# Attention: score and projection matmuls issued as two 64-column halves, exponentials awaited per head

**Trace summary.** The page is one execution under the profiler, slowest core; times in us unless marked ns, Lnnn a source line. Parts: engine busy times, 40 slices in busy tenths (PEclk is TensorE's granted clock), DMA queues, the critical chain, the costliest instruction groups (busy, mean ns, idle before and its releaser), DMA issues. The chain is left out here.

```text
span 3949.2 us, 43947 instructions
## 1 busy us (share of the span) xinstructions
PE 2973.8 (75%) x11349; PEld 980.5 (25%) x11349; DVE 2949.1 (75%) x5125; ACT 1634.1 (41%) x2787; POOL 1056.9 (27%) x932
## 2 busy tenths in 40 slices
PE   2544534688888888898886899999999999555352
PEld 1222221122222222222221222222222222233131
DVE  6888984999999999999983766666666665388324
ACT  1422321244444454444453355555555555433110
POOL 4434322111211121122111122122122121055563
PEclk7766766699999999999997799999999999777576
DMA  1400000010010011001100011110110110000235
GB/s 40 161 5 11 5 0 22 27 30 25 25 35 27 25 29 31 27 25 31 32 13 24 26 37 29 33 37 26 37 35 27 37 32 19 5 23 9 63 99 156
DMA packets 138464, 136.71 MB, mean 35 GB/s; under 512 B 40059, under 2 KB 104601, under 8 KB 138176
## 3 DMA queue, kind: packets, MB, share of 16 engines
q1 hardware_dynamic: 127936, 122.28, 11.1%
q0 software_dynamic: 10240, 11.25, 1.0%
HBM read 79.44 MB, written 63.05 MB: 36 GB/s over the span
## 5 line engine op out<-in xcount | busy, mean ns | idle before, releaser
L1049 ACT ACTIVATE s_pt<-s_scoreT 128x512 f32<-128x512 f32 x2048 | 1107.7, 593 | 961.7 <-PE s_scoreT L1125 776.1
L861 DVE TENSOR_REDUCE s_mx<-s_score 128x1 f32<-128x1024 f32 x1024 | 1242.8, 1218 | 317.8 <-PE s_score L1111 313.6
L1131 PE MATMUL s_psV<-s_pt,s_v_aug 128*64 128x512 f32 x4096 | 1119.8, 625 | 0.5
L1111 PE MATMUL s_score<-s_ka,s_qa 96*128 96x512 bf16 x2048 | 642.0, 396 | 156.2 <-DVE s_mx L861 135.6
L1125 PE MATMUL s_scoreT<-s_qa,s_ka 99*128 99x512 bf16 x2048 | 623.8, 386 | 68.3 <-ACT s_pt L1049 68.3
L860 DVE TENSOR_REDUCE s_mn<-s_score 128x1 f32<-128x1024 f32 x528 | 641.0, 1214 | 42.2 <-PE s_score L1111 36.8
L780 POOL TENSOR_TENSOR s_parts<-s_qk,s_parts 64x1024 bf16<-64x1024 f32 x64 | 135.8, 2121 | 1312.0 <-ACT s_parts L1035 1312.0
L1125 PEld LDWEIGHTS s_scoreT<-s_qa,s_ka 99*128 99x128 bf16 x2048 | 137.1, 98 | 731.5 <-ACT s_pt L1049 549.6
L1131 PEld LDWEIGHTS s_psV<-s_pt,s_v_aug 128*64 128x64 f32 x4096 | 203.9, 135 | 439.7 <-issue 412.7
L1111 PEld LDWEIGHTS s_score<-s_ka,s_qa 96*128 96x128 bf16 x2048 | 183.6, 99 | 487.4 <-DVE s_mx L861 282.7
L1030 ACT ACTIVATE s_qk<-s_misc,s_b_qk 64x512 f32<-64x512 f32 x128 | 87.3, 682 | 338.4 <-PE s_misc L1102 338.4
(11 more groups left out here) (240 smaller groups left out, 3105.0 us busy)
## 6 DMA issues: line engine op xcount, KB each, us to landing
parts_dram<-s_parts SPq DMA_DIRECT2D x64, 384.0 KB, 3.5
s_ka<-parts_dram SPq DMA_DIRECT2D x128, 96.0 KB
s_qa<-parts_dram SPq DMA_DIRECT2D x128, 96.0 KB
slot_x<-s_empty SPq DMA_DIRECT2D x16, 516.0 KB, 7.0
s_xe<-slot_x SPq DMA_DIRECT2D x32, 258.0 KB, 2.8
pair_y<-s_empty SPq DMA_DIRECT2D x16, 512.0 KB, 6.9
s_ka<-parts_dram SPq DMA_DIRECT2D x128, 64.0 KB
s_qa<-parts_dram SPq DMA_DIRECT2D x128, 64.0 KB
```

What stands on the lines that cost most here:

```text
L861: dve.tensor_reduce(mx[:, r, i:i + 1], score[:, i % 2, :, :], AX.XY, ALU.max).then_inc(score_free, 1)
L1049: act.activation(pt[:, h, i % 2, :], scoreT[:, h, :], ACT.Exp, scale=SCALE).then_inc(exp_done, 1)
L1111: last = pe.matmul(score[:, i % 2, half, :], qa[r][0:KROWS, h, bass.ts(t, P)], ka[r][0:KROWS, h, bass.ts(half, HALF)], start=True, stop=True)
L1131: last = pe.matmul(psV[h * VW:(h + 1) * VW, :], v_aug[p][:, t, h, :], pt[:, h, i % 2, :], start=(t == 0), stop=(t == TPB - 1))
```

**Timings so far.**

| what | value |
|---|---|
| median of 3 runs | 3953.49 us (3953.35 to 3955.45) |
| the profiled execution's own time, and its span | 3950.96 us, 3949.2 us |
| TensorE matmul / VectorE / ScalarE / GpSimd busy | 75% / 75% / 41% / 27% |
| value products (L1131), whole span | 4096 instructions, mean 625 ns, 1119.8 us covered |
| the same, 2500 to 3000 us | 860 instructions, mean 618 ns, 232.0 us covered |
| plain scores (L1111), whole span | 2048 matmuls, mean 396 ns |
| transposed scores (L1125), whole span | 2048 matmuls, mean 386 ns |
| TensorE idle for exponentials before L1125, 2500 to 3000 us | 15.2 us |
| VectorE idle for scores before L860, 1000 to 2000 us | 11.0 us |
| exponentials (L1049), whole span | 2048 of mean 593 ns |
| maximum (L861) and minimum (L860) over 1024 keys | 1024 of mean 1218 ns, 528 of mean 1214 ns |
| copies by ScalarE (L1030, L1039) | 682 ns, 601 ns mean |

**Task.**

```python
def _attn_level(x, w_qkv, b_qkv):                      # 8 heads of 16 channels, T = 1024
    qkv = (x @ w_qkv + b_qkv).reshape(B, T, 3, H, hd)
    q, k, v = ...
    scores = jnp.einsum('bhtd,bhsd->bhts', q, k) * D ** (-0.5)
    attn = jax.nn.softmax(scores, axis=-1)
    entropy = jnp.mean(-jnp.sum(attn * jnp.log(attn), axis=-1) / max_ent)
    out = jnp.einsum('bhts,bhsd->bhtd', attn, v)
    ...
    return (out, entropy)

def _fractal(x, w_qkv, b_qkv, depth):                  # at most 5 levels
    out, entropy = _attn_level(x, w_qkv, b_qkv)
    if depth < MAX_DEPTH:
        gate = (entropy < ENTROPY_THRESHOLD).astype(x.dtype)
        return out + gate * _fractal(out, w_qkv, b_qkv, depth + 1)
    return out
```

**Change tried.** Each of the three matmuls with 128 stationary columns becomes two with 64 columns, one for each half of the output partitions, with the same moving data. The semaphore is raised by the second half. The wait for exponentials moves from the start of the step into the issue of the transposed scores, where each head waits for its own.

```diff
@@ -562,6 +562,7 @@
 LN_ZERO = LN_LEAST - 1.0
 BEGIN = 1
+TILE = P // 2
@@ -1095,7 +1096,10 @@
                 def project_tm(j, count):
                     pe.wait_ge(misc_free, count + BEGIN)
-                    pe.matmul(misc[:, 0:3 * D], xT[:, bass.ts(j, P)], w_tm[:, :], start=True, stop=True).then_inc(misc_full, 1)
+                    for c in range(2):
+                        last = pe.matmul(misc[c * TILE:(c + 1) * TILE, 0:3 * D], xT[:, bass.ts(2 * j + c, TILE)], w_tm[:, :],
+                                         start=True, stop=True)
+                    last.then_inc(misc_full, 1)
                 def project_qk(p, half, count):
                     pe.wait_ge(misc_free, count + BEGIN)
@@ -1108,8 +1112,9 @@
                     if not first:
                         pe.wait_ge(score_free, count - 1)
                     for half in range(2):
-                        last = pe.matmul(score[:, i % 2, half, :], qa[r][0:KROWS, h, bass.ts(t, P)],
-                                         ka[r][0:KROWS, h, bass.ts(half, HALF)], start=True, stop=True)
+                        for c in range(2):
+                            last = pe.matmul(score[c * TILE:(c + 1) * TILE, i % 2, half, :], qa[r][0:KROWS, h, bass.ts(2 * t + c, TILE)],
+                                             ka[r][0:KROWS, h, bass.ts(half, HALF)], start=True, stop=True)
                     last.then_inc(score_full, 1)
                 def turn_max(count, ready):
@@ -1118,12 +1123,17 @@
                     pe.transpose(misc_bf[0:SPLITS * 2 * TPB, 0:P], mparts[:, :, :].rearrange("p s n -> p (s n)"),
                                  ident_bf[:, :]).then_inc(misc_full, 1)
-                def scores_T(p, i):
+                def scores_T(p, i, done=None):
+
                     th, t = i // TPB, i % TPB
                     for h in range(2):
-                        pe.matmul(scoreT[:, h, :], ka[p][:, h, bass.ts(t, P)], qa[p][:, h, bass.ts(th, HALF)],
-                                  start=True, stop=True).then_inc(scoreT_full, 1)
+                        if done is not None:
+                            pe.wait_ge(exp_done, done * 2 + h + 1 + BEGIN)
+                        for c in range(2):
+                            last = pe.matmul(scoreT[c * TILE:(c + 1) * TILE, h, :], ka[p][:, h, bass.ts(2 * t + c, TILE)],
+                                             qa[p][:, h, bass.ts(th, HALF)], start=True, stop=True)
+                        last.then_inc(scoreT_full, 1)
                 def products(p, i):
                     t = i % TPB
@@ -1139,13 +1149,13 @@
                         last = pe.transpose(misc[:, bass.ts(j, P)], oT[:, th, bass.ts(j, P)], ident[:, :])
                     last.then_inc(misc_full, 1)
-                def first_scores(s, level):
+                def first_scores(s, level, done=None):
                     p = s % PAIRS
                     for h in range(2):
                         pe.wait_ge(qk_in[p][h], fill(level, s) * (16 * N_QK))
                     pe.wait_ge(m_in[p], fill(level, s) * (16 * N_M))
-                    scores_T(p, 0)
+                    scores_T(p, 0, done)
                 def slot(s, level):
                     b, p = divmod(s, PAIRS)
@@ -1153,11 +1163,12 @@
                     r = (p + 2) % PAIRS
                     pe.wait_ge(v_ready, g + 1)
                     for i in range(STEPS):
-                        pe.wait_ge(exp_done, (g * STEPS + i) * 2 + 2 + BEGIN)
                         if i + 1 < STEPS:
-                            scores_T(p, i + 1)
+                            scores_T(p, i + 1, g * STEPS + i)
                         elif s + 1 < SLOTS:
-                            first_scores(s + 1, level)
+                            first_scores(s + 1, level, g * STEPS + i)
+                        else:
+                            pe.wait_ge(exp_done, (g * STEPS + i) * 2 + 2 + BEGIN)
                         if with_unit(s):
                             if i % TPB == 0:
                                 pe.wait_ge(qk_in[r][i // TPB], fill(level, s + 2) * (16 * N_QK))
```

**Predicted.** The prediction took TensorE to bound the second attention level and VectorE's reductions the first. Its terms, 68 + 8 + 12 - 10 = 78 us saved, gave 3876 us, 8 times in 10 between 3825 and 3960.

**After the run.** Faster: a run takes 3.3% less time than it did.

The changed kernel takes 3821.51 us (median of 4, 3816.85 to 3826.47) against 3953.42 us: a ratio of 0.9666, 95% interval 0.9649 to 0.9683, or 132 us less.

The account below looks back on a forecast made before the run.

Parts of the forecast that it names:

- The step's saving: Second level: 0.10 us at each change of tile width, 0.2 us a step, 0.15 after the holdback; 68 us.
- yardstick: Second level: the 64-column projection starts 0.91 us after the value matmuls, the next transposed scores 1.01 us after them.
- the allowance for instructions: Second level: 0.05 us a step held back from the saving for twice the instructions.
- the term as forecast: Second level: 512 steps x 0.88 x 0.15 = 68 us saved by fewer changes of tile width.
- The wait per head: Second level: TensorE idles for exponentials 15.2 us in 500; a third counted as freed, 12 us.
- The charge: Second level: with the faster step ScalarE's 0.6 us copies bind now and then, taking about 10 us back.
- The first level: First executed attention level: reductions hide the width saving; 8 us at most, as VectorE waits for scores 11 us in 1000.
- The strongest way to slower: Both levels: bf16 halves do not overlap, 0.88 us a step less 0.2 saved; 4490 us; slower in any way: 0.15.

**Why the prediction was wrong, and what it had right.**

**The main cause.** TensorE loses 0.10 to 0.13 us each time it goes from matmuls with 128 stationary columns to ones with 64, or back. The kernel before did so about twice in each of the 512 steps of an attention level, around the two 64-column value matmuls. With scores, transposed scores and projections in halves, only the steps with transposes still do: 155 changes a level are left of 1022. With the halves alone, and the wait for both heads' exponentials left as it was, the kernel took 3851.67 us against 3952.21: some 100 of the 132 us. The direction and this mechanism were forecast, and a kernel made to change width four times a step confirmed it from the other side: 4123.15 us against 3953.36.

The Trainium skill's page "TensorEngine Tiling (Array Packing)", section "Tiling Modes", says that a changed tiling mode, unlike a changed tile, drains TensorE. The traces agree with that rule: behind a change the first weight load starts together with its matmul (in the kernel before both at 2607.58 us), and without one it starts 0.22 us ahead (in the changed kernel 2501.13 against 2501.35 us). In the second level of the kernel before, its opening included, this holds for 1031 of the 1032 matmuls behind a change (load and matmul within 0.02 us); for the 713 others that follow a different line's matmul, the load is 0.21 us ahead in the median.

**The step's saving was mis-sized, and this is where the sum failed first.** The prediction took 0.10 us for each of two changes and held 0.05 us back for twice the instructions, 0.15 us a step. The bare step, one without projections or transposes, fell by 0.25 us, from 1.98 to 1.73. Its yardstick for "no change" was a projection, 64 columns wide like the value matmuls, that starts 0.91 us after them. But these value matmuls had themselves come after a change, with nothing loaded ahead; between neighbours of the same width the next group starts after 0.86 us, so each pair of changes also costs 0.05 us inside the value matmuls (1.08 us covered against 1.02). And the allowance for instructions bought nothing: four halves cover 0.60 us, as two whole matmuls did. By the term as forecast, the second level should have fallen 68 us for the widths; with halves alone it fell 91.4 us, although ScalarE's copies already cost it some 10 us there.

**The wait per head was mis-sized, since it was added to the halves rather than combined with them.** Letting each head's transposed scores wait for that head's exponentials alone was put at 12 us, and the shorter step was charged 10 us for ScalarE's copies. With all matmuls whole, the wait per head brought 6 us (3946.11 us against 3952.21). On top of the halves it brought 30 (3851.67 to 3821.51 us by the medians; 22.6 us of it in the second level). The charge was real, but only where TensorE waits for both heads: with the step at 1.73 us a copy of 0.68 us ahead of the exponentials holds the next transposed scores back. Two bare steps and a projection come to 2 x 1.73 + 0.86 = 4.32 us, and with halves alone they took 4.50. For 58 projections a level that is about 10 us, an estimate from these figures and just what was charged. The wait per head lets head 0's matmuls go ahead, which shortens these two steps to 4.29 us and so takes nearly all of the charge away, and it shortens the start of a slot from 3.18 to 2.97 us. In the slower step of before, a copy did not reach TensorE: the steps behind projections took 1.98 us in the median with either wait, as bare steps did.

**The first level** was put at 8 us at most. What ends with it became 13.2 us shorter. VectorE was busy 480.84 us in 500 (477.81 before), so the level was rightly read as bound by its reductions; only the small remainder was short by 5 us. With the halves alone the same stretch became 6.4 us shorter, so the wait per head made the other 6.8 us.

**The strongest way to slower** was that bf16 halves would not overlap and cost 0.88 us a step. They overlap: four halves cover 0.60 us, as two whole matmuls did. So the forecast of 3876 us was too high by 54 us and its lower bound of 3825 us by 3. Most of that is the second level, where the terms gave 68 + 12 - 10 = 70 us and the traces 114.0: two terms, each taken too small.

**What to carry to other kernels.**

Look for 64-column matmuls, which here came in pairs, between 128-column ones, and compare the distance between starts with that of neighbours of one width. Here a loop in one width saved 0.25 us of 1.98, and splitting only part of it saved 13 us (the plain scores alone) or lost 34 us (the transposed scores alone), because a change of width counts by pairs of neighbours and not by matmuls: count the changes in every kind of step before splitting. When a step becomes shorter, look again at waits that were harmless; one that cost 6 us before cost 30 afterwards.

**What the runs showed of the hardware that was not expected.**

- Two bf16 halves of 64 columns with 96 or 99 rows and 512 moving columns, both reading the same moving data, take the time of one whole matmul: groups started 0.43 to 0.44 us apart in either form. Their weight loads took 108 to 109 ns in the median against 98 for the whole ones, and started ahead of their matmuls.
- The full change costs more than the gap shows: the group after it has lost its weight load's head start, and four fp32 value instructions then cover 1.08 us instead of 1.02. The cost grew nearly in line with the number of changes, from 155 to 2235 a level (0.105 and 0.124 us for each).
- In the changed kernel the halves in the upper columns run beside the 64-column projection, which uses the lower columns only: one pair of transposed score matmuls starts at 2715.20 us together with the first projection matmul. The steps gained nothing by it, as the lower columns still do all their matmuls in a row: the two around this projection took 4.29 us, where two bare steps and a projection add up to 4.32.
